# Expert rows added in DRAM by the scatter itself, instead of on the engines at the end

## The chip, the cores and the metric

The kernel runs on one core of one Trainium2 chip. The metric is the device time of one execution in microseconds (us), as the median of several executions. Line numbers such as L887 are those of the kernel before.

## The reference

One transformer block with conditioned layer norms, for x of 4 batches x 1024 tokens x 128 features (4096 tokens). An attention part comes first; the change leaves its arithmetic alone. Then the feed-forward part, on h, the normalised and modulated x, with 8 experts of width 512, two of which are chosen for each token:

```python
top_scores, top_idx = jax.lax.top_k(sigmoid(h @ gate_w + bias), 2)
w = zeros(T, E).at[arange(T)[:, None], top_idx].add(top_scores / (sum(top_scores) + 1e-6))
eo = einsum('tei,eih->teh', gelu(einsum('th,ehi->tei', h, up_w) + up_b), down_w) + down_b
combined = einsum('teh,te->th', eo * 0.1, w)
shared = (gelu(h @ sw_up + sb_up) @ sw_down + sb_down) * 0.1
out = shared + combined
out = out / (max(abs(out), axis=-1, keepdims=True) + 1e-6)
x = x + gb * out
```

## The kernel before

Five engines each follow an instruction list of their own: TensorE (PE) for matrix products, VectorE (DVE), ScalarE (ACT), GpSimd (POOL) and SyncE (SP). They meet through semaphores. DMAs are issued from the lists of SP, ACT and POOL; the indirect ones, which scatter rows by a list of row numbers, come from POOL.

**Attention** fills about the first 620 us. It goes over the 4 batches and 4 groups of heads each; a planner wrote the order of the steps (`PLAN`). During batch 0, SP also stores zero rows into the DRAM array `routed_rows` (`prefill`, 13 DMAs, at the places listed in `PREFILL_AT`), and at each group SP stores the row of maxima (`store_shift`) that the next group's products need.

**Routing and the shared expert.** PE computes the shared expert for 8 chunks of 512 tokens, ACT copies the result to `acc` (an SBUF array of 32 tiles of 128 tokens x 128 features), and DVE adds the weighted `down_b` terms (L1659, `acc_started`). Meanwhile POOL scatters each token's normalised row twice into `routed_rows` (64 indirect DMAs, L879), so that the rows of one expert lie together. A row carries its weight and its destination with it.

**The expert tiles.** `slot_tiles` goes over 39 slots of 256 rows. For each slot SP loads the rows (L697), PE turns them, multiplies by the up weights (8 products, L1328) and, after ACT's gelu, by the down weights (16 products, L1345). DVE multiplies the result by the row's weight (L1668), and POOL sends it with two indirect DMAs of 128 rows of 512 bytes (L887, `send`) to the DRAM array `routed_results`. This has 2 x 4096 rows: the token's first choice lies in the first half, its second choice in the second half. So each row of the array is written by one scatter only. There is a ring of 6 buffers (`SCHUNK`): SP's load for slot s+6 waits until the scatters of slot s have landed (`results_sent`), and DVE's write into the buffer does so too.

**The end.** When all scatters have landed, SP loads both halves of `routed_results` back, in 8 chunks of 512 tokens, two DMAs of 256 KB a chunk (L708, `results_loaded`). For each chunk:

- POOL adds the first half to `acc` (L900),
- DVE adds the second half (L1684), takes the largest magnitude of each token (L1686), makes 0.1 of it plus 1e-6 (L1689) and its reciprocal (L1693),
- ACT multiplies `acc` by the reciprocal into `fin`, tile by tile (L1068, four instructions),
- DVE multiplies `fin` by 0.1 and by the gate (L1697), for the chunk before in its list,
- POOL adds x (L903, `fin_done`), and SP stores the chunk (L712).

Of the kernel before, what the change touches and what calls it, by code (L numbers as in the profile page):

```python
# [25 lines left out]
ALU = mybir.AluOpType  # L26
ACT = mybir.ActivationFunctionType
AX = mybir.AxisListType
# [3 lines left out]
P = 128  # L32
# [59 lines left out]
PREFILL_ROWS = 6  # L92
PREFILL_AT = [(q, u, 0) for q in range(NG) for u in (2, 5, 8, 10)][:NS * ST // PREFILL_ROWS]
CHORE_UNITS = (0, 1, 4, 5, 6, 7, 8)
# [208 lines left out]
def adaln_block(nc, x, qaT, kaT, qb, kb, vwT, owT, v_b, o_b, cT, wmod, gate_w, gate_b,  # L303
# [5 lines left out]
    with ctx:  # L309
# [3 lines left out]
        def sem(name):  # L313
            return ctx.enter_context(nc.semaphore(name))
# [79 lines left out]
        h2rows = qk[:, 0:rows_end].rearrange("p (n r d) -> p n r d", n=NT, r=2)  # L394
        routed = qk[:, 0:2 * NT * D].rearrange("p (r n d) -> p r n d", r=2, n=NT)
        at = rows_end + E * I
# [19 lines left out]
        past = ones16[0:1, 0:2 * NS * E].bitcast(F32).rearrange("p (k e) -> p k e", k=NS)  # L416
        amax_inv = rs2
        dw = v_all[:, :, :].rearrange("p (e c) h -> p e c h", e=E)
        wT = rest[0:NE, :, :]
# [88 lines left out]
        bias_filled = sem("bias_filled")  # L508
        acc_started = sem("acc_started")
        prefilled = sem("prefilled")  # L510
        route_consts = sem("route_consts")
# [25 lines left out]
        results_loaded = [sem(f"results_loaded{c}") for c in range(NC)]  # L537
        rank0_added = sem("rank0_added")
        fin_step = sem("fin_step")
        inverted = sem("inverted")  # L540
        normalised = sem("normalised")
        gated = sem("gated")
# [52 lines left out]
        def _(sp):  # L595
# [34 lines left out]

            def prefill(n):
                rows = P * PREFILL_ROWS
                sp.dma_start(routed_dram[rows * n:rows * (n + 1), :].rearrange("(n p) d -> p n d", p=P),
                             empty_row[:, :].unsqueeze(1).broadcast_to([P, PREFILL_ROWS, F32_ROW]))\
                  .then_inc(prefilled, 16)
# [53 lines left out]


            sp.wait_ge(rows_sent, 16 * 2 * NT)
            rd = routed_dram.rearrange("(n t p) d -> p n t d", t=ST, p=P)
# [10 lines left out]
            for k in range(SCHUNK):  # L703
                sp.wait_ge(results_sent[k], 16 * ST * ((NS + SCHUNK - 1 - k) // SCHUNK))
            res = result_dram.rearrange("(r n p) d -> p r n d", r=2, p=P)
            for c in range(NC):
                for r in range(2):
                    sp.dma_start(routed[:, r, 4 * c:4 * c + 4, :], res[:, r, 4 * c:4 * c + 4, :])\  # L708
                      .then_inc(results_loaded[c], 16)
            for m in range(NC):  # L710
# [6 lines left out]
        def _(pool):  # L717
# [154 lines left out]
            for r in range(2):  # L872
                for n in range(NT):
                    if n % 4 == 0:
                        if r == 0:
                            pool.wait_ge(h2rows_done, n // 4 + 1)
                        else:
                            pool.wait_ge(second_rows, n // 4 + 1)
                    pool.indirect_dma_start(routed_dram, bass.IndirectOffsetOnAxis(ap=row_at[:, r, n:n + 1], axis=0),  # L879
                                            h2rows[:, n, r, :], None).then_inc(rows_sent, 16)  # L880

            def send(j, k, peeled):

                pool.wait_ge(slot_weighted, SCHUNK * j + k + 1 + 2)
                pool.sem_inc(waited_pool, 1)
                for t in range(ST):
                    pool.indirect_dma_start(  # L887
                        result_dram, bass.IndirectOffsetOnAxis(ap=slot_rows[:, k, t, DEST_COL:DEST_COL + 1].bitcast(U32),
                                                               axis=0),
                        slot_out[:, k, t, :], None, bounds_check=2 * B * T - 1, oob_is_err=False)\  # L890
                        .then_inc(results_sent[k], 16)

            slot_tiles(pool, send)


            for m in range(NC + 2):
                if m < NC:
                    pool.wait_ge(results_loaded[m], 32)
                    a = acc[:, 4 * m:4 * m + 4, :]
                    pool.tensor_tensor(a, a, routed[:, 0, 4 * m:4 * m + 4, :], ALU.add).then_inc(rank0_added, 1)  # L900
                if m >= 2:
                    pool.wait_ge(gated, m - 1)
                    pool.tensor_tensor(fin[:, m - 2, :, :], fin[:, m - 2, :, :], x_sb[:, 4 * m - 8:4 * m - 4, :],  # L903
                                       ALU.add).then_inc(fin_done, 1)


        @block.scalar
        def _(act):
# [123 lines left out]
            copy_out(NC - 1, 1)  # L1032
            for c in range(NC):
                act.wait_ge(wt_filled, c + 1)
                if c >= 2:
                    act.wait_ge(bias_filled, c - 1)
                act.activation(wT[:, c % 2, :], ps[c % 2][0:NE, :], ACT.Copy).then_inc(wt_copied, 1)


# [22 lines left out]
            slot_tiles(act, step)  # L1062


            for m in range(NC):
                act.wait_ge(inverted, m + 1)
                for t in range(4):
                    ins = act.activation(fin[:, m, t, :], acc[:, 4 * m + t, :], ACT.Copy,  # L1068
                                         scale=amax_inv[:, m % 2, t:t + 1])
                ins.then_inc(normalised, 1)  # L1070

# [281 lines left out]
        def _(dve):  # L1353
# [289 lines left out]
            def copy_down(j, k):  # L1643
                e = dve.value_load(expert_of[0:1, bass.ds(SCHUNK * j + k, 1)], min_val=0, max_val=E - 1)
                dve.tensor_copy(dr[:, k % 2, :, :].rearrange("p c h -> p (c h)"),
                                dw[:, bass.ds(e, 1), :, :].rearrange("p n c h -> p (n c h)")).then_inc(down_copied, 1)

            dve.wait_ge(table_done, 1)
            dve.wait_ge(bias_loaded, 16 * 9)
# [29 lines left out]
            for m in range(NC + 1):  # L1679
                if m < NC:  # L1680
                    cc = m % 2
                    sums = acc[:, 4 * m:4 * m + 4, :]
                    dve.wait_ge(rank0_added, m + 1)
                    dve.tensor_tensor(sums, sums, routed[:, 1, 4 * m:4 * m + 4, :], ALU.add).then_inc(fin_step, 1)  # L1684
                    dve.wait_ge(fin_step, 3 * m + 1)
                    dve.tensor_reduce(amax[:, cc, :], sums, AX.X, ALU.max, apply_absolute_value=True)\  # L1686
                        .then_inc(fin_step, 1)
                    dve.wait_ge(fin_step, 3 * m + 2)
                    dve.tensor_scalar(amax[:, cc, :], amax[:, cc, :], 0.1, 1e-6, ALU.mult, ALU.add).then_inc(fin_step, 1)  # L1689
                    dve.wait_ge(fin_step, 3 * m + 3)  # L1690
                    if m >= 2:
                        dve.wait_ge(normalised, m - 1)
                    dve.reciprocal(amax_inv[:, cc, :], amax[:, cc, :]).then_inc(inverted, 1)  # L1693
                if m >= 1:
                    cc = (m - 1) % 2
                    dve.wait_ge(normalised, m)
                    dve.scalar_tensor_tensor(out=fin[:, m - 1, :, :], in0=fin[:, m - 1, :, :], scalar=0.1,  # L1697
                                             in1=gates[:, 1, (m - 1) // 2:(m - 1) // 2 + 1, :].broadcast_to([P, 4, D]),
                                             op0=ALU.mult, op1=ALU.mult).then_inc(gated, 1)

# [31 lines left out]
```

## Time and profile before

| what | value |
|---|---|
| time, median of 3 runs (lowest, highest) | 952.75 us (951.93, 956.62) |
| the profiled execution: its time | 946.68 us |
| the profiled execution: its span, first to last instruction | 944.9 us |
| busy shares of the span: PE, DVE, ACT, POOL | 84%, 59%, 51%, 39% |
| DMA packets, bytes | 59889, 60.41 MB |

The span is what the rows below are timed in: they start at 0 and end at 944.9. The profiled execution's time is 1.78 us longer than its span, and 6.07 us shorter than the median of the three runs. A busy share is a mean over stages of different kinds: attention up to about 620 us, routing and the shared expert up to about 750, the expert tiles up to about 903, the end after that.

### The profile page before, as it was taken

Reading aid. Unit: us, or ns where it says so; the run is one execution under the profiler, and the core shown is the slowest. Engines: PE = TensorE matmul, PEld = TensorE weight load, DVE = VectorE, ACT = ScalarE, POOL = GpSimd, SP = SyncE. Lnnn points to the kernel's source line nnn. Section 1 sums busy time; section 2 is a strip of 40 time slices with the busy share of each in tenths; the row PEclk is TensorE's granted clock in tenths of the full one; section 3 lists DMA queues with packets and bytes.
Section 4 is the critical chain, followed back from the end, with each engine's and each line's share of the span. In section 5 each row is a group of like instructions: output and inputs, shape, how many; then the busy total and the mean of one; then the engine's idle time right before and its main releaser. Section 6 shows DMA issues by size and latency. Waiting matters only on the chain.

```text
span 944.9 us, 17782 instructions
## 1 busy us (share of the span) xinstructions
PE 797.1 (84%) x5518; PEld 472.1 (50%) x5518; DVE 556.7 (59%) x1212; ACT 486.6 (51%) x1010; POOL 372.3 (39%) x500
## 2 busy tenths in 40 slices
PE   4649999898999997999999999887997299999900
PEld 4423444343444543444544434334775199999900
DVE  3269877687777876777877867039202044444446
ACT  0301666665676563776565657743542155555512
POOL 2200343213235254235255442120677445555555
PEclk9855899999999997999999999897996599999955
DMA  5161321621001301001401000050111212222162
GB/s 103 51 173 50 114 86 53 177 79 52 19 18 48 121 23 53 19 18 44 126 22 51 3 2 1 2 177 25 40 54 55 68 47 73 67 68 69 43 190 77
DMA packets 59889, 60.41 MB, mean 64 GB/s; under 512 B 9441, under 2 KB 53996, under 8 KB 57379
## 3 DMA queue, kind: packets, MB, share of 16 engines
q1 hardware_dynamic: 52866, 49.84, 18.5%
q0 software_dynamic: 4544, 8.47, 2.8%
q10 hardware_dynamic: 2400, 1.11, 0.6%
q8 instruction: 42, 0.69, 0.3%
q14 instruction: 37, 0.30, 0.1%
HBM read 36.87 MB, written 22.95 MB: 63 GB/s over the span
## 4 chain that ended last, share of the span: by engine, by line
PE 62%; POOL 9%; DVE 9%; issue 7%; ACT 5%; DMA 5%; SPq 1%; ACTq 0%; POOLq 0%; DVEq 0%
PE bank L1195 15%; PE bank L1128 13%; PE bank L1179 10%; PE bank L1328 7%; PE bank L1345 7%; POOL routed_rows L879 6%; ACT probs L961 4%; PE bank L1131 2%; DMA QK<-qk_parts 2%; DVE rowmax L1451 2%; PE bank L1205 1%; PE bank L1103 1%; DMA probs<-in_kb 1%; DVE QK L1697 1%; PE bank L1320 1%
## 5 line engine op out<-in xcount | busy, mean ns | idle before, releaser
L1451 DVE TENSOR_REDUCE rowmax<-bank 128x1 f32<-128x512 f32 (+3 forms) x608 | 363.0, 656 | 119.8 <-PE bank L1131 81.9
L961 ACT ACTIVATE probs<-bank 128x512 f32<-128x512 f32 (+1 forms) x608 | 301.2, 596 | 138.2 <-PE bank L1179 136.7
L1128 PE MATMUL bank<-QK 72*128 72x512 bf16 (+3 forms) x768 | 230.0, 350 | 14.9 <-DMA QK<-qk_parts 14.7
L1179 PE MATMUL bank<-QK 75*128 75x512 bf16 (+3 forms) x768 | 210.6, 338 | 17.7 <-ACT probs L961 10.9
L1195 PE MATMUL bank<-probs,vg 128*32 128x512 f32 (+3 forms) x1536 | 154.7, 520 | 1.1 <-POOL probs L835 1.1
L835 POOL TENSOR_SCALAR_AFFINE_SELECT probs<-probs 128x512 f32<-128x512 f32 x128 | 80.1, 635 | 162.1 <-ACT probs L961 152.0
L1128 PEld LDWEIGHTS bank<-QK 72*128 72x128 bf16 x768 | 74.2, 101 | 121.3 <-DVE rowmax L1451 50.9
L1179 PEld LDWEIGHTS bank<-QK 75*128 75x128 bf16 x768 | 71.8, 100 | 98.5 <-ACT probs L961 59.0
L887 POOL DMA_INDIRECT routed_results<-QK x78 | 76.7, 983 | 79.8 <-DVE QK L1668 66.6
L1131 PE MATMUL bank<-maskb,identb 128*128 128x128 bf16 x512 | 104.6, 232 | 0.0
L879 POOL DMA_INDIRECT routed_rows<-QK,row_at x64 | 61.7, 964 | 46.1 <-DVE QK L1524 26.9
L798 POOL TENSOR_SCALAR gparts<-gmax 128x32 bf16<-128x32 f32 x16 | 4.7, 293 | 184.5 <-DVE gmax L1458 184.5
L1195 PEld LDWEIGHTS bank<-probs,vg 128*32 128x32 f32 x1536 | 40.8, 112 | 72.1 <-issue 46.0
L1345 PEld LDWEIGHTS bank<-vg,probs 128*128 128x128 f32 x624 | 75.6, 192 | 2.0
L1345 PE MATMUL bank<-vg,probs 128*128 128x128 f32 x624 | 75.8, 275 | 0.0
L1328 PE MATMUL bank<-hT,vg 128*128 128x256 f32 x312 | 75.6, 386 | 0.0
L1049 ACT ACTIVATE probs<-bank,ubr 128x256 f32<-128x256 f32 x156 | 68.5, 473 | 5.8 <-PE bank L1328 3.5
L1668 DVE TENSOR_SCALAR QK<-bank,QK 128x128 f32<-128x128 f32 x78 | 23.8, 347 | 62.6 <-PE bank L1345 62.6
L1328 PEld LDWEIGHTS bank<-hT,vg 128*128 128x128 f32 x312 | 57.3, 194 | 6.5
L1131 PEld LDWEIGHTS bank<-maskb,identb 128*128 128x128 bf16 x512 | 53.2, 104 | 13.7 <-issue 1.2
L1042 ACT ACTIVATE hT<-bank 128x256 f32<-128x256 f32 x39 | 14.9, 383 | 82.0 <-PE bank L1320 82.0
L1659 DVE TENSOR_TENSOR y_all<-bank,y_all 128x512 f32<-128x512 f32 x8 | 5.5, 692 | 52.2 <-PE bank L1310 52.2
(187 smaller groups left out, 777.4 us busy)
## 6 DMA issues: line engine op xcount, KB each, us to landing
QK<-qk_parts SPq DMA_DIRECT2D x96, 192.0 KB
qk_parts<-parts SPq DMA_DIRECT2D x16, 384.0 KB, 2.6
routed_rows<-empty_row SPq DMA_DIRECT2D x13, 390.0 KB, 4.9
QK<-routed_rows SPq DMA_DIRECT2D x39, 130.0 KB, 2.2
QK<-routed_results SPq DMA_DIRECT2D x16, 256.0 KB, 5.1
QK<-in_up_w SPq DMA_DIRECT2D x1, 2048.0 KB, 9.6
v_all<-in_down_w SPq DMA_DIRECT2D x8, 256.0 KB, 6.4
out<-QK SPq DMA_DIRECT2D x8, 256.0 KB, 2.3
```

What stands on the lines that cost most here:

```text
L835: pool.affine_select(out=pr4[:, u % PR, :, 0:P], in_=pr4[:, u % PR, :, 0:P], compare_op=ALU.is_ge, fill=0.0, base=0, pattern=[[0, HG], [1, ...
L879: pool.indirect_dma_start(routed_dram, bass.IndirectOffsetOnAxis(ap=row_at[:, r, n:n + 1], axis=0), h2rows[:, n, r, :], None).then_inc(row ...
L887: pool.indirect_dma_start(result_dram, bass.IndirectOffsetOnAxis(ap=slot_rows[:, k, t, DEST_COL:DEST_COL + 1].bitcast(U32), axis=0), slot_ ...
L961: act.activation(pr4[:, u % PR, h:h + pack(w), 0:w], exp_bank[XBANK[nx][0]][:, 0:w * pack(w)].rearrange("p (h t) -> p h t", h=pack(w)), AC ...
L1049: act.activation(hact[:, k % 2, m, 0:SLOTS], ps[m][:, 0:SLOTS], ACT.Gelu, bias=ubr[:, k % SCHUNK, m:m + 1]).then_inc(slot_gelu, 1)
L1128: m = mm(bank[:, w * n:w * n + w], QS4[0:KA, q % NG, h0 + n, P * i:P * i + P], KS4[0:KA, q % NG, h0 + n, c0:c0 + w], start=True, stop=not ...
L1131: m = mm(bank[:, w * n + w - P:w * n + w], identb[:, :], maskb[:, :], start=False, stop=True)
L1179: m = mm(exp_bank[bank][:, w * n:w * n + w], KS4[0:KB, q, h + n, P * j:P * j + P], QS4[0:KB, q, h + n, t0:t0 + w], start=True, stop=True)
L1195: m = mm(out_bank[32 * h:32 * h + 32, t0 - CH * c:CH], vg[:, q % 2, j, h, :], pr4[:, u % PR, h, 0:w], start=(j == 0), stop=(j == 4 * c + 3))
L1328: mm(ps[m][:, 0:SLOTS], ur[:, k % 2, P * m:P * m + P], slotT[:, k % 2, :], start=True, stop=True).then_inc(slot_up, 1)
L1345: last = mm(ps[4 + k % 2][:, P * t:P * t + P], hact[:, k % 2, m, P * t:P * t + P], dr[:, k % 2, m, :], start=(m == 0), stop=(m == IT - 1))
L1451: dve.tensor_reduce(rowmax[:, q % 2, h0:h0 + nh, i, c0 // CH], row_bank[RBANK[NR * (q % NG) + f][0]][:, 0:w * nh].rearrange("p (h s) -> p ...
```

## The change

The sum over a token's shared output and its two experts is made in DRAM. After it is finished, `acc` is stored from the ACT queue into the first half of `routed_results` (8 DMAs of 256 KB, `store_acc`, each after a `down_b` add). The second half is filled with zeros by three more prefills in batch 0 (11, 11 and 10 tiles of 64 KB). POOL's scatters (`send`) carry `compute_op=ALU.add`: each adds its rows to what stands there. They are not ordered among themselves; POOL waits once, before the first, until all of `acc` is stored. At the end SP loads the first half into `acc` and the second half into a new array `second`, with as many DMAs of the same sizes as before.

The end's work for a chunk is dealt out anew. DVE adds the two halves, takes the largest magnitude, multiplies, and makes the reciprocal. POOL multiplies the sum by 0.1 times the gate (`gate_tenth`, made once by DVE earlier). DVE then does the rest for the chunk before, in four instructions of 128 x 128: times the reciprocal, plus x. ACT has no work left there, and POOL's two adds are gone.

```diff
-PREFILL_AT = [(q, u, 0) for q in range(NG) for u in (2, 5, 8, 10)][:NS * ST // PREFILL_ROWS]
+PREFILLS = NS * ST // PREFILL_ROWS
+ZERO_ROWS = 11
+ZERO_FILLS = -(-NT // ZERO_ROWS)
+PREFILL_AT = [(q, u, 0) for q in range(NG) for u in (2, 5, 8, 10)][:PREFILLS + ZERO_FILLS]
...
             def prefill(n):
+                if n >= PREFILLS:
+                    first, end = ZERO_ROWS * (n - PREFILLS), min(ZERO_ROWS * (n - PREFILLS + 1), NT)
+                    sp.dma_start(result_dram[B * T + P * first:B * T + P * end, :].rearrange("(n p) d -> p n d", p=P),
+                                 empty_row[:, 0:D].unsqueeze(1).broadcast_to([P, end - first, D]))\
+                      .then_inc(prefilled, 16)
+                    return
...
             for c in range(NC):
-                for r in range(2):
-                    sp.dma_start(routed[:, r, 4 * c:4 * c + 4, :], res[:, r, 4 * c:4 * c + 4, :])\
-                      .then_inc(results_loaded[c], 16)
+                sp.dma_start(acc[:, 4 * c:4 * c + 4, :], res[:, 0, 4 * c:4 * c + 4, :]).then_inc(results_loaded[c], 16)
+                sp.dma_start(second[:, 4 * c:4 * c + 4, :], res[:, 1, 4 * c:4 * c + 4, :]).then_inc(results_loaded[c], 16)
...
-                        slot_out[:, k, t, :], None, bounds_check=2 * B * T - 1, oob_is_err=False)\
+                        slot_out[:, k, t, :], None, bounds_check=2 * B * T - 1, oob_is_err=False, compute_op=ALU.add)\
                         .then_inc(results_sent[k], 16)
+            pool.wait_ge(acc_stored, 16 * NC)
             slot_tiles(pool, send)
-            for m in range(NC + 2):
-                if m < NC:
-                    pool.wait_ge(results_loaded[m], 32)
-                    a = acc[:, 4 * m:4 * m + 4, :]
-                    pool.tensor_tensor(a, a, routed[:, 0, 4 * m:4 * m + 4, :], ALU.add).then_inc(rank0_added, 1)
-                if m >= 2:
-                    pool.wait_ge(gated, m - 1)
-                    pool.tensor_tensor(fin[:, m - 2, :, :], fin[:, m - 2, :, :], x_sb[:, 4 * m - 8:4 * m - 4, :],
-                                       ALU.add).then_inc(fin_done, 1)
+            pool.wait_ge(gate_scaled, 1)
+            for m in range(NC):
+                pool.wait_ge(summed, m + 1)
+                pool.tensor_tensor(fin[:, m, :, :], acc[:, 4 * m:4 * m + 4, :],
+                                   gate_tenth[:, m // 2:m // 2 + 1, :].broadcast_to([P, 4, D]), ALU.mult)\
+                    .then_inc(gated, 1)
...
+            def store_acc(c):
+                act.wait_ge(acc_started, c + 1)
+                act.dma_start(res[:, 0, 4 * c:4 * c + 4, :], acc[:, 4 * c:4 * c + 4, :]).then_inc(acc_stored, 16)
             for c in range(NC):
                 act.wait_ge(wt_filled, c + 1)
                 if c >= 2:
                     act.wait_ge(bias_filled, c - 1)
                 act.activation(wT[:, c % 2, :], ps[c % 2][0:NE, :], ACT.Copy).then_inc(wt_copied, 1)
+                if c >= 1:
+                    store_acc(c - 1)
+            store_acc(NC - 1)
...
-            for m in range(NC):
-                act.wait_ge(inverted, m + 1)
-                for t in range(4):
-                    ins = act.activation(fin[:, m, t, :], acc[:, 4 * m + t, :], ACT.Copy,
-                                         scale=amax_inv[:, m % 2, t:t + 1])
-                ins.then_inc(normalised, 1)
...
+            dve.wait_ge(y_fetched, 4 * B - 2)
+            dve.tensor_scalar(gate_tenth[:, :, :], gates[:, 1, :, :], 0.1, None, ALU.mult).then_inc(gate_scaled, 1)
             dve.wait_ge(table_done, 1)
...
             for m in range(NC + 1):
                 if m < NC:
                     cc = m % 2
+                    dve.wait_ge(results_loaded[m], 32)
                     sums = acc[:, 4 * m:4 * m + 4, :]
-                    dve.wait_ge(rank0_added, m + 1)
-                    dve.tensor_tensor(sums, sums, routed[:, 1, 4 * m:4 * m + 4, :], ALU.add).then_inc(fin_step, 1)
+                    dve.tensor_tensor(sums, sums, second[:, 4 * m:4 * m + 4, :], ALU.add).then_inc(summed, 1)
...
                 if m >= 1:
                     cc = (m - 1) % 2
-                    dve.wait_ge(normalised, m)
-                    dve.scalar_tensor_tensor(out=fin[:, m - 1, :, :], in0=fin[:, m - 1, :, :], scalar=0.1,
-                                             in1=gates[:, 1, (m - 1) // 2:(m - 1) // 2 + 1, :].broadcast_to([P, 4, D]),
-                                             op0=ALU.mult, op1=ALU.mult).then_inc(gated, 1)
+                    dve.wait_ge(gated, m)
+                    dve.wait_ge(inverted, m)
+                    for t in range(4):
+                        n = 4 * (m - 1) + t
+                        ins = dve.scalar_tensor_tensor(out=fin[:, m - 1, t, :], in0=fin[:, m - 1, t, :],
+                                                       scalar=amax_inv[:, cc, t:t + 1], in1=x_sb[:, n, :],
+                                                       op0=ALU.mult, op1=ALU.add)
+                    ins.then_inc(fin_done, 1)
+                if m < NC:
+                    dve.wait_ge(fin_step, 2 * m + 2)
+                    dve.reciprocal(amax_inv[:, m % 2, :], amax[:, m % 2, :]).then_inc(inverted, 1)
```

## Rows read from the trace of the kernel before

**Rows 1.** The page's 40 slices: busy tenths of PE and of POOL.
```profile
PE   4649999898999997999999999887997299999900
...
POOL 2200343213235254235255442120677445555555
```

**Rows 2.** Chain that ended last, 740 to 945: start, us, what.
```profile
745.73 2.37 DMA routed_rows<-QK,row_at
...
902.17 2.10 DMA routed_results<-QK
```

**Rows 3.** PE and SP around one slot: start, us, instruction.
```profile
883.43 0.37 SPq L697 DMA_DIRECT2D QK<-routed_rows  x1
...
885.67 0.38 PE L1320 MATMUL bank<-ident,QK 128*128 128x128 f32 x2
...
889.40 0.38 PE L1320 MATMUL bank<-ident,QK 128*128 128x128 f32 x2
```

**Rows 4.** POOL in the expert tiles, in order of time, idle before in brackets.
```profile
760.49 0.99 POOL L887 DMA_INDIRECT routed_results<-QK  x1 [13.81 <-DVE QK L1668]
...
879.87 0.98 POOL L887 DMA_INDIRECT routed_results<-QK  x1 [1.46 <-DVE QK L1668]
881.15 0.98 POOL L887 DMA_INDIRECT routed_results<-QK  x1 [0.30 <-issue]
...
902.17 0.98 POOL L887 DMA_INDIRECT routed_results<-QK  x1 [0.30 <-issue]
```

**Rows 5.** All engines at the end, 904 to 940, in order of time.
```profile
911.06 1.26 POOL L900 TENSOR_TENSOR y_all<-y_all,QK 128x512 f32<-128x512 f32 x1 [1.72 <-DMA QK<-routed_results]
...
914.33 0.66 DVE L1697 SCALAR_TENSOR_TENSOR QK<-QK,gates 128x512 f32<-128x512 f32 x1
...
914.90 0.68 DVE L1684 TENSOR_TENSOR y_all<-y_all,QK 128x512 f32<-128x512 f32 x1
...
919.84 0.40 DVE L1689 TENSOR_SCALAR amax<-amax 128x4 f32<-128x4 f32 x1
920.17 1.26 POOL L900 TENSOR_TENSOR y_all<-y_all,QK 128x512 f32<-128x512 f32 x1
920.27 0.18 DVE L1693 RECIPROCAL rs<-amax 128x4 f32<-128x4 f32 x1
920.37 1.62 DVE L1697 SCALAR_TENSOR_TENSOR QK<-QK,gates 128x512 f32<-128x512 f32 x1
...
932.39 0.68 DVE L1684 TENSOR_TENSOR y_all<-y_all,QK 128x512 f32<-128x512 f32 x1
...
936.98 1.26 POOL L903 TENSOR_TENSOR QK<-QK,x_sb 128x512 f32<-128x512 f32 x1 [0.63 <-DVE QK L1697]
```

**Rows 6.** DVE on tiles of 128 x 128, in order of time.
```profile
639.91 1.11 DVE L1536 TENSOR_SCALAR y_all<-x_sb,mv,rs 128x128 f32<-128x128 f32 x4
...
659.88 0.29 DVE L1595 TENSOR_TENSOR wq<-qf,tile_start 128x128 f32<-128x128 f32 x1
660.09 0.42 DVE L1598 TENSOR_TENSOR qf<-qf 128x256 f32<-128x256 f32 x1
```

**Rows 7.** The page's DMA issues: count, KB each, median us to landing.
```profile
routed_rows<-empty_row SPq DMA_DIRECT2D x13, 390.0 KB, 4.9
QK<-routed_rows SPq DMA_DIRECT2D x39, 130.0 KB, 2.2
```

**Rows 8.** POOL's groups by shape: busy us, mean ns, idle before.
```profile
L887 POOL DMA_INDIRECT routed_results<-QK x78 | 76.7, 983 | 79.8 <-DVE QK L1668 66.6 <-issue 13.2
L879 POOL DMA_INDIRECT routed_rows<-QK,row_at x64 | 61.7, 964 | 46.1 <-DVE QK L1524 26.9 <-issue 19.2
```

**Rows 9.** DVE's last add of a `down_b` term.
```profile
727.51 0.69 DVE L1659 TENSOR_TENSOR y_all<-bank,y_all 128x512 f32<-128x512 f32 x1 [1.02 <-PE bank L1310]
```

**Rows 10.** SP's issues from 200 to 290, in order of time.
```profile
200.87 0.66 SPq L629 DMA_DIRECT2D QK<-qk_parts  x1
216.78 0.78 SPq L639 DMA_DIRECT2D QK<-shift  x1
```

More of the change, by code:

```diff
@@ L394, in adaln_block @@
         h2rows = qk[:, 0:rows_end].rearrange("p (n r d) -> p n r d", n=NT, r=2)
-        routed = qk[:, 0:2 * NT * D].rearrange("p (r n d) -> p r n d", r=2, n=NT)
         at = rows_end + E * I
@@ L417, in adaln_block @@
         amax_inv = rs2
+        second = qk[:, 0:NT * D].rearrange("p (n d) -> p n d", n=NT)
+        gate_tenth = obg
         dw = v_all[:, :, :].rearrange("p (e c) h -> p e c h", e=E)
@@ L509, in adaln_block @@
         acc_started = sem("acc_started")
+        acc_stored = sem("acc_stored")
         prefilled = sem("prefilled")
@@ L537, in adaln_block @@
         results_loaded = [sem(f"results_loaded{c}") for c in range(NC)]
-        rank0_added = sem("rank0_added")
         fin_step = sem("fin_step")
         inverted = sem("inverted")
-        normalised = sem("normalised")
+        gate_scaled = sem("gate_scaled")
+        summed = sem("summed")
         gated = sem("gated")
@@ L688, in _ @@
                 sp.dma_start(dw[:, e, :, :], down_w[e, :, :].rearrange("(c p) h -> p c h", p=P)).then_inc(ffn_loaded, 16)
+            res = result_dram.rearrange("(r n p) d -> p r n d", r=2, p=P)
             sp.wait_ge(rows_sent, 16 * 2 * NT)
@@ L704, in _ @@
                 sp.wait_ge(results_sent[k], 16 * ST * ((NS + SCHUNK - 1 - k) // SCHUNK))
-            res = result_dram.rearrange("(r n p) d -> p r n d", r=2, p=P)
             for c in range(NC):
-                for r in range(2):
-                    sp.dma_start(routed[:, r, 4 * c:4 * c + 4, :], res[:, r, 4 * c:4 * c + 4, :])\
-                      .then_inc(results_loaded[c], 16)
+                sp.dma_start(acc[:, 4 * c:4 * c + 4, :], res[:, 0, 4 * c:4 * c + 4, :]).then_inc(results_loaded[c], 16)
+                sp.dma_start(second[:, 4 * c:4 * c + 4, :], res[:, 1, 4 * c:4 * c + 4, :]).then_inc(results_loaded[c], 16)
             for m in range(NC):
@@ L1032, in _ @@
             copy_out(NC - 1, 1)
+            res = result_dram.rearrange("(r n p) d -> p r n d", r=2, p=P)
+            def store_acc(c):
+                act.wait_ge(acc_started, c + 1)
+                act.dma_start(res[:, 0, 4 * c:4 * c + 4, :], acc[:, 4 * c:4 * c + 4, :]).then_inc(acc_stored, 16)
             for c in range(NC):
@@ L1681, in _ @@
                     cc = m % 2
+                    dve.wait_ge(results_loaded[m], 32)
                     sums = acc[:, 4 * m:4 * m + 4, :]
-                    dve.wait_ge(rank0_added, m + 1)
-                    dve.tensor_tensor(sums, sums, routed[:, 1, 4 * m:4 * m + 4, :], ALU.add).then_inc(fin_step, 1)
-                    dve.wait_ge(fin_step, 3 * m + 1)
-                    dve.tensor_reduce(amax[:, cc, :], sums, AX.X, ALU.max, apply_absolute_value=True)\
-                        .then_inc(fin_step, 1)
@@ L1688, in _ @@
-                    dve.wait_ge(fin_step, 3 * m + 2)
+                    dve.tensor_tensor(sums, sums, second[:, 4 * m:4 * m + 4, :], ALU.add).then_inc(summed, 1)
+                    dve.wait_ge(summed, m + 1)
+                    dve.tensor_reduce(amax[:, cc, :], acc[:, 4 * m:4 * m + 4, :], AX.X, ALU.max,
+                                      apply_absolute_value=True).then_inc(fin_step, 1)
+                    dve.wait_ge(fin_step, 2 * m + 1)
                     dve.tensor_scalar(amax[:, cc, :], amax[:, cc, :], 0.1, 1e-6, ALU.mult, ALU.add).then_inc(fin_step, 1)
-                    dve.wait_ge(fin_step, 3 * m + 3)
@@ L1691, in _ @@
-                    if m >= 2:
-                        dve.wait_ge(normalised, m - 1)
-                    dve.reciprocal(amax_inv[:, cc, :], amax[:, cc, :]).then_inc(inverted, 1)
                 if m >= 1:
                     cc = (m - 1) % 2
-                    dve.wait_ge(normalised, m)
-                    dve.scalar_tensor_tensor(out=fin[:, m - 1, :, :], in0=fin[:, m - 1, :, :], scalar=0.1,
-                                             in1=gates[:, 1, (m - 1) // 2:(m - 1) // 2 + 1, :].broadcast_to([P, 4, D]),
-                                             op0=ALU.mult, op1=ALU.mult).then_inc(gated, 1)
+                    dve.wait_ge(gated, m)
```

## The prediction

> **What bounds the kernel now.** I read the slices first, to see which engine fills which stage [rows 1]. PE is full through the expert tiles, slices 33 to 38, and idle in the last two, where POOL is half busy. So the change touches two stages with different limits.
>
> Then the chain of waits. Into the expert tiles it runs over POOL's last scatter of rows, issued at 745.73; out of them over the landing of the last result scatter, 2.10 us after its issue at 902.17 [rows 2]. Between, PE alone sets the pace: it turns the rows of successive slots at 885.67 and 889.40, so a slot takes 3.73 us [rows 3]. POOL spends 0.98 us on each of a slot's two scatters and 0.30 us between them, then waits 1.46 us for DVE's result [rows 4]. Of those 1.46 us, 0.30 are what it spends between any two. So POOL has 1.16 us to spare in a slot, 0.58 per scatter.
>
> After the last scatter, the timeline of all engines [rows 5]. DVE sets the pace there: its first instruction for a chunk comes at 914.90 and, five chunks on, at 932.39, so 3.50 us per chunk. One row looks odd: L1697 takes 0.66 us at 914.33, but 1.62 at 920.37. In the second case POOL had begun an add (L900) at 920.17, which ran until 921.43; 921.43 + 0.56 is 921.99, just where L1697 ends. So a two-input DVE instruction does its work only after POOL's two-input one. L1689, on 4 elements, is held in the same way (0.40 us), the reciprocal is not (0.18 us while POOL runs). This decides the new order.
>
> **The change, part by part.**
>
> *The end.* Removed: POOL's add ahead of DVE's first (DVE can start when a chunk's loads are in, where POOL starts now), ACT's scaling, POOL's add of x after the last DVE instruction. Added for each chunk: a POOL multiplication, as large as L900 (1.26 us), which starts when DVE's sum is made, and four DVE instructions of 128 x 128 with a scalar of each partition and two inputs. For those the nearest row is L1536: four in 1.11 us, that is 0.34 us each, 0.26 from one to the next [rows 6]. I take 1.12 us for the four.
>
> A chunk's pace on DVE, from the start of its sum: sum over at 0.69; POOL multiplies from 0.76 to 2.02; the maximum runs meanwhile; L1689 is held and ends at 2.06; the four for the chunk before run from 2.03 to 3.15; the reciprocal starts at 3.07, the next sum at 3.17. (The starts before an end are the overlap of about 0.1 us that rows 5 show between instructions that don't depend on each other.) So 3.17 us in place of 3.50, although POOL and ACT do less: the multiplication stands in DVE's way.
>
> The second chunk's loads are in at 911.06 [rows 5], and the first chunk is through its maximum by then. Chunk 8's sum starts at 911.06 + 6 x 3.17 = 930.08. From there 3.15 us to the end of chunk 7's four, a reciprocal that ends 0.18 us later, and 1.12 us for the last four, with 0.03 us for a wait: 934.5. Now the last add of x ends at 936.98 + 1.26 = 938.24. The gain is 3.8 us. Bounds: if the four start 0.21 us apart and take 0.29, as two-input instructions without a partition's scalar do (659.88, then 660.09 [rows 6]), they cost 0.92, the pace is 2.97, and the gain 5.2. If they don't overlap, 4 x 0.34 = 1.36, the pace is 3.41, and the gain 2.1. What comes after `fin_done` stays.
>
> *The last scatter's landing.* The loads wait for it, so what the sum in DRAM adds to it is on the path once. No row of this kernel shows an adding scatter. At least it adds nothing; at most the old rows are fetched first, a trip of the size of a load of rows, 2.2 us [rows 7]. I take 1.0 us, the middle, as neither end is nearer.
>
> *POOL's cost for a scatter.* Here too no row shows the adding form. Call what it adds d. From below, 0; from above 0.98, if each row's second address costs as much as the whole instruction now. The nearest rows are the two kinds of scatter before: 0.983 us with a check of bounds, 0.964 without [rows 8]. An option more made 0.02 us there, so I take 0. If d is not 0 but below 0.58, PE keeps the pace, and only the last four scatters, which run back to back and end at 902.17 + 0.98 = 903.15 [rows 4], come later, by 4d: at most 2.3 us.
>
> The Trainium skill speaks on both sides of this, for what no row can show. Its page "Collectives: The Full Stack", section "The bandwidth ceiling: the fold count and why AG ≠ RS ≠ AR", says that an add in the DMA path costs no cycles for the adding, but reads from two sources, and so has two read descriptors where a copy has one; by that d would be well above 0. "DMA: Bandwidth & Descriptors", section "Anatomy of one DMA — SWDGE (gpsimd) path", says that many descriptors can be written before their cost shows; by that d is near 0.
>
> *The waits and the ring.* POOL's new wait for `acc_stored` holds back all sends. The `down_b` adds end at 728.20 [rows 9]. ACT's list now holds each weight copy (L1037) until the add of an earlier chunk is done and its store issued. An issue takes SP 0.37 to 0.78 us [rows 3, 10], so even if all of a store's issue came on top, eight chunks lose less than 8 us: the last store is issued by 737 and landed well before 760. PE needs the stage done when the scattered rows have landed, at 748.10 [rows 2], and the first send comes at 760.49 [rows 4]: hidden, by more than 10 us. Without that cover each us of it would be a us of the end. Behind DVE's wait for `y_fetched` stand the weight copies for the first slots; it asks only for adds that POOL makes at the end of attention, before the routing begins.
>
> The landing also turns the ring: the load for the last slot is issued at 883.43, when the scatters of 6 slots before are in, lands 2.2 us later and is used at 889.40 [rows 3, 7]. So 3.8 us to spare; 2d + the added landing would have to exceed them.
>
> *The fills.* Three more DMAs from SP in batch 0, group 3. SP's list is empty between 200.87 and 216.78 [rows 10]. The second, issued at about 209 (an estimate: unit 8 of the group's 12, between these two rows), has 704 KB against 390 KB in 4.9 us [rows 7], so at most 8.8 us: landed by 218. The maxima's row, issued at 216.78, is needed for the next batch only. Nothing; without the cover 1 or 2 us.
>
> *Sum:* -3.8 + 1.0 + 0 = -2.8 us. From the profiled execution's 946.68 that is 943.9; from the median, 6.07 us above it, 950.0.
>
> **The rivals.**
>
> *POOL becomes the bound (the slower side).* If d is above 0.58, the scatters run back to back from 760.49, and the last ends at 760.49 + 78 x (1.285 + d) - 0.30, now 903.15. At d = 0.75 that is 918.9, 15.8 us later: 966 with the rest of the sum. At 0.98 it is 33.7 us later: 984. It decides from d = 0.64 on, where the whole is 4.8 us slower. For it: a sum has one more address per row, and POOL has little to spare. Against it: the 0.02 us of rows 8.
>
> *The landing stops the ring.* If an adding scatter lands more than 3.8 us later, each turn of the ring, 5.5 in 39 slots, loses the excess. With 6 us: 5.5 x 2.2 + 6 - 3.8 = +14, so 967. For it: every slot's rows are read, added and written in DRAM. Against it: the last plain scatter lands 1.1 us after POOL is done with it [rows 2, 4], and the ring has more than three times that to spare.
>
> *The multiplication doesn't hold DVE back.* Then a chunk takes 0.72 + 0.72 + 0.17 + 1.04 + 0.1 = 2.75 us, chunk 8's sum starts at 927.6, the end comes 4.0 us later, and with the landing the sum is -5.6: 947.1. For it: the four short instructions come last in DVE's order, after POOL's has run most of its way. Against it: L1697 and L1689 in rows 5.
>
> *The loads set the pace of the end.* For it: they are as many and as large as now, and DVE now wants them earlier. Against it: at 920.17 POOL starts on a chunk without any wait for its loads [rows 5]. Should they come at 3.5 us a chunk, the gain shrinks to nothing: 953.
>
> **How the numbers follow.** The forecast has 0.50; its own bounds reach from -5.2 to -2.1 + 2.2 + 2.3 = +2.4, so 947.5 to 955.2. POOL as the bound 0.22, the ring 0.06, the free multiplication 0.16, the loads 0.06. The range takes in the free multiplication (947.1) and POOL's bound up to d = 0.75: 946.5 to 966. It leaves out 0.11 of POOL's case, half of the ring's 0.06 and 0.03 at the lower end. A measurement can tell about 0.5%, 4.8 us, from no change. Faster by more: the free multiplication and the edge of the forecast, 0.20. Slower by more: POOL, the ring and the forecast's other edge, 0.30. The rest, 0.50, within.
>
> **What would show it.** A slot of 3.73 us between PE's turns, and POOL's idle time of 1.46 us less 2d. L887's duration gives d; its landing, less 2.3 us, the added trip. In the end: DVE's sums 3.17 us apart, the small L1689 held to the end of POOL's multiplication, the four in about 1.1 us. The prediction is wrong if POOL never waits for DVE in the expert tiles, if SP's loads of rows land after PE wants them, or if a chunk of the end takes under 2.9 or over 3.5 us.

## The result, and the profile after

| | kernel before | changed kernel |
|---|---|---|
| first comparison, median of 4 runs each (lowest, highest) | 952.34 us (951.52, 956.62) | 943.33 us (939.91, 946.81) |
| its ratio, 95% interval | | 0.9897 (0.9849 to 0.9944) |
| second comparison, median of 35 and of 12 runs | 946.62 us (941.89, 957.32) | 943.0 us (936.27, 948.47) |
| its ratio, 95% interval | | 0.9962 (0.9935 to 0.9989) |
| span of the profiled execution | 944.9 us | 945.0 us |

The change makes the kernel faster, by under 1%: by 9.0 us in the first comparison, whose 943.33 lies below the range that was predicted (946.5 to 966), and by 3.6 us in the second, with three times as many runs of the changed kernel and nine times as many of the one before. One of those 35 runs, of 957.32 us, counts as slow and is left out of the ratio.

Not the whole sum is made in DRAM: only the shared output and a token's first choice meet there, in the first half. A second choice is added to a zero, and DVE still adds the two halves. So of a chunk's two additions of results one leaves the engines.

The two profiled spans are the same. That needs a word first, since executions of one kernel differ by ten microseconds. In the 35 runs these differences go with the mean granted clock of TensorE: it is 0.903 to 0.905 in the six runs under 944 us, and 0.892 to 0.898 in the six over 949.5. The changed kernel's profile issued its last scatter of input rows here (start, us, instruction):

```profile
751.47 0.96 POOL L889 DMA_INDIRECT routed_rows<-QK,row_at  x1 [0.30 <-issue]
```

and a second profile of the very same kernel (e1 below) here:

```profile
740.27 0.96 POOL L889 DMA_INDIRECT routed_rows<-QK,row_at  x1 [0.30 <-issue]
```

The kernel before had it at 745.73 [rows 2], and at 746.21 in its second profile. So attention and routing vary by 11 us from execution to execution of the same kernel, and nearly all that the change does comes after that point. I count from the start of that scatter:

| us from the start of the last scatter of input rows | before | after | difference of the stage |
|---|---|---|---|
| POOL's last result scatter is over | 157.42 | 160.69 | +3.27 |
| first load of results is issued | 158.68 | 161.96 | +0.01 |
| last chunk is finished (`fin_done`) | 192.51 | 190.85 | -4.94 |
| end of the span | 199.17 | 193.53 | -3.98 |

The sum is -5.6 us. The second profiles (e4 and e1 below) give 199.29 and 194.23: -5.1, by stage +3.57, +0.02, -4.67 and -3.98.

**Expert tiles.** POOL of the changed kernel, in order of time, with the idle time before each in brackets, against [rows 4]:

```profile
766.21 1.62 POOL L898 DMA_INDIRECT routed_results<-QK  x1 [13.78 <-issue]
768.13 1.59 POOL L898 DMA_INDIRECT routed_results<-QK  x1 [0.30 <-issue]
...
815.49 1.58 POOL L898 DMA_INDIRECT routed_results<-QK  x1 [1.01 <-issue]
...
901.28 1.56 POOL L898 DMA_INDIRECT routed_results<-QK  x1 [0.30 <-issue]
903.15 1.56 POOL L898 DMA_INDIRECT routed_results<-QK  x1 [0.30 <-issue]
...
910.60 1.56 POOL L898 DMA_INDIRECT routed_results<-QK  x1 [0.30 <-issue]
```

A scatter takes 1.56 us where it took 0.98, one starts every 1.86 us, and the wait for DVE of 1.46 us is gone: two scatters are 3.72 us. PE's turns of rows, against [rows 3], still come 3.73 us apart:

```profile
891.39 0.38 PE L1330 MATMUL bank<-ident,QK 128*128 128x128 f32 x2
...
895.12 0.38 PE L1330 MATMUL bank<-ident,QK 128*128 128x128 f32 x2
```

So both engines are bounds at once, by accident, and what POOL once loses it can't make up. At 815.49 it pauses for 1.01 us where 0.30 is usual; each of the seven profiles with adding scatters has one such pause. The kernel before has one too, but there the next wait for DVE takes it up:

```profile
852.24 0.99 POOL L887 DMA_INDIRECT routed_results<-QK  x1 [1.14 <-issue]
```

What caused the pause was not found. Near the end, DVE's result for the slot before the last, and POOL's first scatter of it, are

```profile
902.57 0.61 DVE L1681 TENSOR_SCALAR QK<-bank,QK 128x128 f32<-128x128 f32 x2 [2.34 <-PE bank L1355]
...
905.01 1.56 POOL L898 DMA_INDIRECT routed_results<-QK  x1 [0.30 <-DVE QK L1681]
```

so POOL follows DVE after 1.83 us, where it was 0.85 before (897.46 to 898.31). That lag is 1.0 of the 3.27 us; the last four scatters, at 0.58 more each, are the other 2.3.

**The end.** All engines, in order of time, one chunk in the middle and the last one, against [rows 5]:

```profile
922.55 0.65 DVE L1697 TENSOR_TENSOR y_all<-y_all,QK 128x512 f32<-128x512 f32 x1
923.24 0.69 DVE L1699 TENSOR_REDUCE amax<-y_all 128x4 f32<-128x512 f32 x1
923.29 1.26 POOL L911 TENSOR_TENSOR QK<-y_all,obg 128x512 f32<-128x512 f32 x1 [1.81 <-DVE y_all L1697]
923.97 0.61 DVE L1702 TENSOR_SCALAR amax<-amax 128x4 f32<-128x4 f32 x1
...
924.49 1.12 DVE L1709 SCALAR_TENSOR_TENSOR QK<-QK,rs,x_sb 128x128 f32<-128x128 f32 x4
...
925.63 0.65 DVE L1697 TENSOR_TENSOR y_all<-y_all,QK 128x512 f32<-128x512 f32 x1
...
938.66 1.27 POOL L911 TENSOR_TENSOR QK<-y_all,obg 128x512 f32<-128x512 f32 x1 [1.81 <-DVE y_all L1697]
...
941.18 1.14 DVE L1709 SCALAR_TENSOR_TENSOR QK<-QK,rs,x_sb 128x128 f32<-128x128 f32 x4
```

DVE's sums come 3.07 us apart (922.55, 925.63), L1702 on 4 elements takes 0.61 us and ends when POOL's multiplication does (923.29 + 1.26 = 924.55), and the four take 1.12.

**After the last chunk.** Each engine's list ends with an instruction that the trace calls DRAIN; POOL's goes on for some us after its last work. Drains of the kernel before (duration in ns three times, since there is one of each; then its start in us):

```profile
L309 POOLq DRAIN  x1: 7768/7768/7768, 936.9 to 936.9; - x1
...
L309 SPq DRAIN  x1: 13/13/13, 940.7 to 940.7; - x1
```

and of the changed one:

```profile
L312 POOLq DRAIN  x1: 5725/5725/5725, 938.6 to 938.6; - x1
...
L312 SPq DRAIN  x1: 13/13/13, 944.8 to 944.8; - x1
```

SP gets to its drain when the last store has landed. In the kernel before that is at 940.7, and the span goes on to 944.9: until POOL's drain is over, at 936.9 + 7.8 = 944.7. POOL's last add ended at 938.24, so its drain lasted 6.5 us longer than POOL's work. In the changed kernel POOL's last instruction ends at 939.93, its drain at 944.3, and it is the store that comes last. The two are 0.5 us apart there (944.3 and 944.8). I had not looked behind `fin_done` at all.

### The profile page after: what moved, and what is told of

Its sections match the earlier page's. It is cut to its first block, busy times and chain, and to the rows that moved or that the text cites. A ratio compares the mean times of both kernels' runs of the same rounds, so it can differ in the third digit from the quotient of the medians.

```text
span 945.0 us, 17781 instructions
## 1 busy us (share of the span) xinstructions
PE 800.1 (85%) x5518; PEld 473.2 (50%) x5518; DVE 559.4 (59%) x1237; ACT 476.6 (50%) x978; POOL 405.6 (43%) x492
## 4 chain that ended last, share of the span: by engine, by line
PE 70%; issue 8%; DVE 7%; ACT 6%; DMA 5%; POOL 2%; SPq 1%; ACTq 1%; POOLq 0%; DVEq 0%
PE bank L1205 15%; PE bank L1138 12%; PE bank L1189 10%; PE bank L1355 7%; PE bank L1338 7%; ACT probs L970 4%; PE bank L1275 3%; PE bank L1283 3%; DMA QK<-qk_parts 3%; PE bank L1141 2%; DVE rowmax L1461 2%; PE bank L1215 1%; PE bank L1320 1%; PE bank L1113 1%; PE bank L1330 1%
## 5 line engine op out<-in xcount | busy, mean ns | idle before, releaser
L898 POOL DMA_INDIRECT routed_results<-QK x78 | 121.8, 1561 | 38.0 <-issue 37.7
L579 POOL TENSOR_TENSOR rest<-qf,parts 128x512 f32<-128x512 f32 x14 | 16.2, 1156 | 47.5 <-ACT parts L944 47.5
```

The costliest lines, as they stand in the source:

```text
L898: pool.indirect_dma_start(result_dram, bass.IndirectOffsetOnAxis(ap=slot_rows[:, k, t, DEST_COL:DEST_COL + 1].bitcast(U32), axis=0), slot_ ...
```

## The experiments

All were timed against the kernel before on the same chip. Times from the last scatter of input rows are called "from the scatter"; before they are 199.2 to 199.3 us, after 193.5 and 194.2.

**e1: the changed kernel again.** No edit.

> The changed kernel, unaltered, timed in more rounds. The rows of the two profiles, each taken from its last scatter of input rows on, differ by 5.6 us: +3.3 up to the loads at the end, -4.9 from the loads to the last chunk, -4.0 from the last chunk to the end of the span. If that is all there is, the ratio is about 0.994 (-5.6 us). If attention or the start gained as well, it stays near the 0.990 (-9 us) that was measured first.

Median 943.0 us, ratio 0.9962 (0.9935 to 0.9989): -3.6 us, with -6.2 to -1.0 as the interval. The 5.1 to 5.6 us of the traces lie in it, the first -9 does not. (The first comparison's own interval, -14.4 to -5.3, still holds the 5.6.) No gain of attention or of the start shows.

**e2: plain scatters.**

```diff
-  ..., oob_is_err=False, compute_op=ALU.add)
+  ..., oob_is_err=False)
```

> The changed kernel with plain scatters: the rows overwrite what stands in DRAM in place of being added, so the shared expert's part is lost for the rows that are written. Theory: the adding costs 0.58 us of POOL per scatter and nothing in landing; then POOL's scatters take 0.98 us again, it waits for DVE in each slot, the last scatter ends 3.3 us earlier, and the time is 3.3 us under the changed kernel's. Rival: the landing of an added row counts too; then it is 4 to 5 us under it.

POOL's group of result scatters in e2 (busy us, mean ns of one, idle time before them and what ended it):

```profile
L898 POOL DMA_INDIRECT routed_results<-QK x78 | 76.7, 983 | 79.8 <-DVE QK L1681 52.8 <-issue 27.1
```

and POOL's closing drain in e2:

```profile
L312 POOLq DRAIN  x1: 7768/7768/7768, 927.8 to 927.8; - x1
```

The scatters take 0.983 us and POOL waits for DVE again. The last result scatter is over at 157.44 us from the scatter, as in the kernel before, so 3.3 us earlier than in the changed one (3.8 than in e1). The loads follow it after 1.27 us, as behind adding scatters, so the rival of a longer landing is out. The median is 939.78, 3.2 us under e1's, ratio 0.9933 (0.9908 to 0.9958). In the trace only 1.8 to 2.5 us arrive at the end (191.8 us from the scatter), because the drain has gone back to 7.8 us and now comes last: POOL's last instruction ends at 929.09, the drain at 935.6, the span at 935.8. From the last chunk to the end it takes 4.3 us here, against 6.7 in the kernel before and 2.7 in the changed one.

**e3: one small POOL instruction behind the last chunk.**

```diff
+            pool.wait_ge(fin_done, NC)
+            pool.memset(mhalf[:, :], -0.5)
```

> The changed kernel with one small fill (128 x 4) on POOL, after the last chunk is done by DVE, writing over a constant that nothing reads any more. Theory: the span ends some 4.4 to 6.5 us after POOL's last instruction, because POOL's closing drain takes that long, and the old kernel paid for it since POOL did the last add; then this costs 2 to 4 us against the changed kernel. Rival: the drain has nothing to do with POOL's last instruction; then it costs 0.1 us.

The fill in e3, in order of time:

```profile
937.14 0.10 POOL L915 MEMSET mhalf<- 128x4 f32 x1 [2.45 <-DVE QK L1711]
```

and the closing drains of POOL and SP:

```profile
L312 POOLq DRAIN  x1: 4527/4527/4527, 937.1 to 937.1; - x1
...
L312 SPq DRAIN  x1: 13/13/13, 939.6 to 939.6; - x1
```

The store has landed at 939.6, POOL's drain ends at 941.6, the span at 941.9. That is 4.8 us after DVE's last instruction, in place of 2.7: 2.1 us for a fill of 0.1. The medians (943.59 against e1's 943.0) can't tell 0.6 from 2.

**e4: the kernel before again.** No edit.

> The kernel before, unaltered, for a second profile of it. Ratio 1.000. If POOL's closing drain is a matter of POOL's last instruction, it again ends 6.5 us after that, and some 4 us after the last store has landed; if it was an accident of one execution, not.

POOL's drain lasts 7.767 us and ends 6.5 us after POOL's last add; SP was ready at 941.3, the span is 945.5. Median 947.72, ratio 1.0021 (0.9999 to 1.0043): two sets of the same kernel, 12 and 35 runs, differ by 1.1 us in their medians and by 2 us by the ratio, which is what a ratio here can be off by.

**e5: the kernel before, POOL done earlier.** Two of POOL's eight adds of x go to DVE, and nothing else changes:

```diff
# POOL
-                if m >= 2:
+                if 2 <= m < NC:
...
# DVE, after its multiplication by the gate
+                    if m >= NC - 1:
+                        dve.wait_ge(gated, m)
+                        dve.tensor_tensor(fin[:, m - 1, :, :], fin[:, m - 1, :, :], x_sb[:, 4 * m - 4:4 * m, :],
+                                          ALU.add).then_inc(fin_late, 1)
# SP
-                sp.wait_ge(fin_done, m + 1)
+                sp.wait_ge(fin_done, m + 1) if m < NC - 2 else sp.wait_ge(fin_late, m - NC + 3)
```

> The kernel before, with the add of x for the last two chunks moved from POOL to DVE, so that POOL's last instruction is the add for chunk 6, at about 934.2 in place of 938.2; DVE's last ends at about 937.1. Theory: the closing drain of POOL lasts 6.5 us from its last instruction on and set the end of the kernel before; then the span ends 4 us earlier (about 0.996) although the end's arithmetic is only 1.1 us shorter. Rival: what follows the last store is fixed; then it is 1.1 us.

POOL's last add and DVE's last instruction in e5, in order of time:

```profile
931.34 1.64 POOL L904 TENSOR_TENSOR QK<-QK,x_sb 128x512 f32<-128x512 f32 x1 [0.63 <-DVE QK L1698]
...
935.29 0.69 DVE L1703 TENSOR_TENSOR QK<-QK,x_sb 128x512 f32<-128x512 f32 x1
```

and the closing drains:

```profile
L309 POOLq DRAIN  x1: 8150/8150/8150, 931.3 to 931.3; - x1
...
L309 SPq DRAIN  x1: 13/13/13, 938.5 to 938.5; - x1
```

POOL ends at 932.98 and its drain 6.5 us later, still 1.0 us after the last store; 195.5 us from the scatter, so -3.7 us against the kernel before. Of these, the part behind the last chunk gives 2.9 (3.7 us in place of 6.7) and the arithmetic from the loads on 1.4, less 0.7 by which the last scatter happened to be later. So the rival, a fixed part behind the last store, is out, but the drain is not all of the gain. Ratio 0.9951 (0.9922 to 0.9980), -4.6 us; median 941.48. Two instructions moved are worth two thirds of the whole change in the traces, and as much as it in the timed runs.

**e6: adding scatters with the old end.** The kernel before, whose scatters add onto an array with zeros in both halves:

```diff
-PREFILL_AT = [...][:NS * ST // PREFILL_ROWS]
+PREFILLS = NS * ST // PREFILL_ROWS
+ZERO_ROWS = 22
+ZERO_FILLS = -(-2 * NT // ZERO_ROWS)
+PREFILL_AT = [...][:PREFILLS + ZERO_FILLS]
...
-  ..., oob_is_err=False)
+  ..., oob_is_err=False, compute_op=ALU.add)
```

> The kernel before, with adding scatters onto an array of which both halves were filled with zeros in batch 0 (three more prefills of 22 or 20 tiles), and its own end. Theory: the adding form costs 0.58 us of POOL per scatter, which shows at the end only, as 3.4 us until the last rows are in; POOL's closing drain is 4.45 us behind adding scatters and 6.5 behind plain ones, in all four profiles of the changed kernel and its variants; so +3.4 - 2.0 = +1.4 us from the last scatter of input rows to the end of the span. Rival: the drain goes by what POOL does at the end, not by the scatters; then +3.4. Second rival: the adding scatters' landing counts as well; then +4 or more.

POOL's last add in e6:

```profile
935.36 1.26 POOL L912 TENSOR_TENSOR QK<-QK,x_sb 128x512 f32<-128x512 f32 x1 [0.63 <-DVE QK L1706]
```

and its closing drain:

```profile
L312 POOLq DRAIN  x1: 5722/5722/5722, 935.3 to 935.3; - x1
```

The last result scatter is over at 161.4 us from the scatter (+4.0), the last chunk 196.3 (+3.8), and the span 201.0, +1.8 (+1.7 against e4): the drain is 2 us shorter although POOL does what it did before. Ratio 1.0013 (0.9978 to 1.0047). In the trace the adding alone is a small loss; the timed runs can't tell it from nothing.

**e7: no multiplication on POOL.** The gate and the factor 0.1 are left out, DVE's four read `acc`:

```diff
-            pool.wait_ge(gate_scaled, 1)
-            for m in range(NC): ...            # POOL's multiplication
...
-                    dve.wait_ge(gated, m)
...
-  in0=fin[:, m - 1, t, :],
+  in0=acc[:, n, :],
```

> The changed kernel without POOL's multiplication by the gate (the gate and the factor 0.1 on the result are left out; DVE reads the sums directly). Theory: DVE and POOL take turns in the end, and the multiplication costs DVE some 0.4 us a chunk; DVE's sums come 2.7 us apart in place of 3.07, L1702 takes 0.17 us in place of 0.61, and the last chunk is done 2.5 us earlier. Rival: the loads set the pace; then the sums stay 3 us apart and DVE waits for them.

DVE in the end of e7, in order of time:

```profile
925.00 0.66 DVE L1691 TENSOR_TENSOR y_all<-y_all,QK 128x512 f32<-128x512 f32 x1
925.70 0.69 DVE L1693 TENSOR_REDUCE amax<-y_all 128x4 f32<-128x512 f32 x1
926.42 0.17 DVE L1696 TENSOR_SCALAR amax<-amax 128x4 f32<-128x4 f32 x1
...
927.63 0.66 DVE L1691 TENSOR_TENSOR y_all<-y_all,QK 128x512 f32<-128x512 f32 x1
```

The sums come 2.63 us apart, the small instruction takes 0.17, DVE waits for no load after the second chunk, and the span ends 191.4 us from the scatter, 2.2 to 2.9 us earlier than the changed kernel's. The multiplication holds DVE back by 0.44 us a chunk. (e7 and e8 ran once each, 943.89 and 936.38 us, so only their traces say anything.)

**e8: half of each row.** Only 64 of 128 columns are added (the other half of the expert outputs is left out).

```diff
-  slot_out[:, k, t, :], None, ...
+  slot_out[:, k, t, 0:D // 2], None, ...
```

> The changed kernel, whose scatters add only the first 64 of the 128 columns of each row (the other half of the expert outputs is left out). If the 0.58 us are a cost for each row, the scatter still takes 1.56 us of POOL; if for the bytes, about 1.27, and POOL waits for DVE again.

The scatters' group on POOL (busy us, mean ns of one, idle time before them):

```profile
L898 POOL DMA_INDIRECT routed_results<-QK x78 | 121.7, 1561 | 38.6 <-issue 38.3 <-DVE QK L1681 0.3
```

and POOL's DMA queue on the page (packets, MB, share):

```profile
q0 software_dynamic: 13280, 6.38, 5.6%
```

1.561 us and as many packets as the changed kernel (its queue stands in the last section), with half the bytes of each row: the cost does not go by the bytes. The number of rows was not varied.

**e9: the end dealt out to suit both engines.** The changed kernel, with ACT back in the end, and POOL given only what fits beside DVE's maximum:

```diff
# ACT
+            for m in range(NC - 1):            # as before the change: fin = acc * amax_inv, tile by tile
...
# POOL, in place of the multiplication
+            for q in range(POOLED):            # 6
+                pool.wait_ge(gated, q + 1)
+                pool.wait_ge(summed, q + 3)
+                pool.tensor_tensor(fin[:, q, 0:2, :], fin[:, q, 0:2, :], x_sb[:, 4 * q:4 * q + 2, :], ALU.add)\
+                    .then_inc(pool_done, 1)
...
# DVE, chunk before
+                    dve.tensor_tensor(fin[:, q, :, :], fin[:, q, :, :],
+                                      gate_tenth[:, q // 2:q // 2 + 1, :].broadcast_to([P, 4, D]), ALU.mult)\
+                        .then_inc(gated, 1)
+                    dve.wait_ge(gated, m)
+                    dve.tensor_tensor(fin[:, q, t0:4, :], fin[:, q, t0:4, :], x_sb[:, 4 * q + t0:4 * q + 4, :],
+                                      ALU.add).then_inc(fin_done, 1)   # t0 = 2 where POOL adds, else 0
```

The last chunk keeps the four instructions of the changed kernel, after a multiplication by the gate on DVE.

> The changed kernel with its end dealt out so that DVE and POOL seldom want the same moment: ACT multiplies by the reciprocal (idle until now), DVE multiplies by the gate and adds x to half of each chunk, POOL adds x to the other half while DVE takes the next maximum (0.7 us, as long as that), and the last two chunks' x is added by DVE, so that POOL is done early. Theory: DVE's sums come 2.6 to 2.7 us apart in place of 3.07, the last chunk is done about 2.2 us sooner, and POOL's closing drain ends before the last store has landed: 191.7 us from the last scatter of input rows to the end of the span, where the changed kernel has 193.5 to 194.2 and the kernel before 199.2; ratio to the kernel before about 0.992. Rival: the loads come too late for this pace; then DVE waits for them and the gain is under 1 us.

Two of DVE's sums in the end of e9 and POOL's last add, in order of time:

```profile
917.59 0.66 DVE L1709 TENSOR_TENSOR y_all<-y_all,QK 128x512 f32<-128x512 f32 x1
...
920.24 0.66 DVE L1709 TENSOR_TENSOR y_all<-y_all,QK 128x512 f32<-128x512 f32 x1
...
929.00 0.72 POOL L917 TENSOR_TENSOR QK<-QK,x_sb 128x256 f32<-128x256 f32 x1 [1.92 <-DVE y_all L1709]
```

and the closing drains:

```profile
L313 POOLq DRAIN  x1: 5175/5175/5175, 929.0 to 929.0; - x1
...
L313 SPq DRAIN  x1: 13/13/13, 935.5 to 935.5; - x1
```

2.65 us a chunk, POOL's drain over at 934.2, before the last store at 935.5; 192.3 us from the scatter (0.6 more than expected, 1.3 to 2.0 less than the changed kernel). Median 940.25 against 947.01, ratio 0.9938 (0.9915 to 0.9961): faster than the kernel before, and in the trace faster than the changed one. The medians of two different comparisons don't settle the second.

## Why the prediction was wrong

- **The total.** Forecast -2.8 us, measured -9.0 in the first comparison and -3.6 in the second; the traces, from the scatter on, say -5.1 to -5.6. The first comparison holds 3.4 to 3.9 us that no stage shows and that more runs did not repeat. The range was an absolute one, counted from three runs' median, 952.75, when the same kernel's median over 35 runs is 946.6. As a difference it reached from -6.2 to +13.3 us: the first comparison's -9.0 lies outside, the second's -3.6 and the traces' values inside. That -3.6 is so near to -2.8 is luck, as the terms below missed by up to 4 us each.
- **The step that failed: "What comes after `fin_done` stays."** It gained 4.0 us (6.66 to 2.68), the largest error of the sum. In the kernel before, POOL's drain ended 4 us after the last store had landed. Two things took it off the path. The change took POOL's last instruction from the end: in e2, with plain scatters, this alone leaves 4.3 us, so 2.3 gained. And behind adding scatters the drain is 2 us shorter: that is the other 1.6. e3 puts POOL's work back to the end (+2.1 us); e5 takes some of it away from the kernel before (2.9 us less behind the last chunk); e6 has the shorter drain with the old end (4.7 us in place of 6.7).
- **POOL's cost for a scatter: d taken as 0, measured 0.58.** That was in the bounds but mis-sized. It is the very value from which POOL becomes the bound, and POOL's waits for DVE vanished, which the prediction had named as a sign of its failure. The price is 3.3 us (3.6 in the second profiles), where 4d was to be at most 2.3: 4d is 2.3, and with both engines at 3.72 and 3.73 us POOL also keeps what it lags behind DVE, 1.0 us more than before, 0.7 of it from the one pause. The 0.02 us for a check of bounds [rows 8] was a row of the same instruction, but of another kind of option.
- **The landing: taken as 1.0, measured 0.0.** The last scatter lands 2.70 us after its issue in place of 2.10, but POOL's own part of that grew by 0.58. So the loads follow POOL's last scatter after 1.27 us, as before (1.26).
- **The end's arithmetic: forecast -3.8, measured -4.94.** Right in its mechanism: DVE and POOL take turns, the small instruction is held, the four take 1.12 us. The pace was 3.07 us and not 3.17, mostly since the four start 0.09 us before the held instruction is over (924.49 against 924.58), where 0.03 was taken: 0.6 us in six chunks. The second chunk began 6.0 us after the first load's issue, not 6.65: another 0.6.
- **The rivals.** The free multiplication didn't happen: e7 shows what it would have been worth (2.63 us a chunk; 2.75 was worked out). The ring had room, though less: the last slot's rows are asked for at 891.61, land within 2.3 us and are turned at 895.12, so 1.2 us of the 3.8 are left. The loads were never what DVE waited for after the first chunk.
- **The hidden edits** cost nothing that shows: the last `acc` store was issued by 734.3, 32 us ahead of the first scatter, and the maxima's row for the next batch followed the one before it after 32.6 us (32.3 before).

The errors went both ways: +3.3 for POOL over the forecast, -4.0 for the drain, -1.1 for the arithmetic, -1.0 for the landing. Their sum is -2.8, from the forecast's -2.8 to the trace's -5.6.

Still open: whether the change is worth 3.6 us or 5.1 to 5.6, between which the intervals don't decide. (All 86 runs of the kernel before in the later comparisons and e4, on two chips, have a median of 947.2, 4.2 above the changed kernel's 12.) Open too is why POOL's drain is shorter behind adding scatters.

## What to carry to other kernels

Look behind the last useful instruction too: what each engine does between its own last work and the end of the span can be the longest wait of the end, and an engine with a slow close should be done first (e5: two instructions moved, -3.7 us in the trace). A scatter that adds is dearer for the engine that issues it; whether that matters is a question of its slack per step, here 0.58 us per scatter, all of it used up, so that no later delay was made up. And where executions scatter by 1%, count each trace from an event just ahead of the change.

## What the runs showed of the hardware

- POOL's closing drain ended 6.5 us after POOL's last instruction in the four profiles with plain result scatters (before, e2, e4, e5), and 4.4 to 4.5 us after it in the seven with adding ones (after, e1, e3, e6, e7, e8, e9), whatever that last instruction was: behind adding scatters an add or a multiplication of 1.26 us, a fill of 0.10, or the last scatter itself (e7). That it is the kind of scatter, two pairs show that differ in little else: e2 and the changed kernel, e6 and the kernel before. Why was not found.
- An adding scatter of 128 rows takes 1.56 us of POOL, a plain one 0.98, and with rows of half the bytes it is 1.56 still (e8). The page of the kernel before counts 4544 packets on POOL's queue for 142 scatters, 32 each. The changed kernel's page has (packets, MB, share)

```profile
q0 software_dynamic: 13280, 8.48, 6.6%
```

  so 8736 more for the 78 that add: 144 each, 112 more than a plain one. The bytes are the same.
- The Trainium skill, "Collectives: The Full Stack", section "The bandwidth ceiling: the fold count and why AG ≠ RS ≠ AR", says of the add in a ReduceScatter that it needs two source reads, and so two read descriptors for each chunk. The trace agrees that adding is dearer, though not with a factor of two (1.59 in POOL's time, 4.5 in packets); read descriptors by themselves no run here shows.
- The Trainium skill, "DMA: Bandwidth & Descriptors", section "Anatomy of one DMA — SWDGE (gpsimd) path", says that many descriptors can be issued before their cost shows. Here 0.58 us showed with 128 rows, and the measurement decides.
